# Graph-network kernel on one core: second pass on normalised rows, neighbour weights applied to its sums, nodes in runs of 32, and a range check or-ed chunk by chunk

## What was changed

Pass 2 now multiplies by `x1` itself, split with a fixed scale of 2^12, and `w_neigh_0` is applied to the sums of each group of 512 nodes: ScalarE copies them from PSUM, one product of 128x512 goes to a bank of its own, and VectorE adds the self part. A node's place is now partition x 32 + tile instead of tile x 128 + partition, so one partition's rows lie together in DRAM. The maximum over the partitions is found with one product of an all-ones matrix and a diagonal matrix, where there were a turn, a reduction and a spreading product. The norm of `w_neigh_0` is not loaded or computed any more. The check of the entries looks at each chunk (512 words) as it is cast. The held blocks of pass 2 have other places.

```diff
-C_STATS, C_STD, C_NORM, C_TURN, C_COPY, C_SMALL, C_SPLIT, C_SELF, C_COPY_RT = 0, 1, 1, 2, 3, 4, 5, 6, 7
-HELD_CHUNKS = {1: {6: 1}, 2: {0: 1, 3: 1, 6: 2}, 3: {0: 2, 3: 1, 6: 1, 7: 1}, 4: {0: 2, 3: 1, 6: 1, 7: 1},
-               5: {0: 2, 3: 1, 6: 1, 7: 1}, 6: {0: 2, 3: 1, 6: 1, 7: 1}, 7: {0: 2, 3: 1, 6: 1}}
+C_STATS, C_STD, C_NORM, C_SPLIT, C_TURN, C_COPY, C_SELF, C_COPY_RT = 0, 1, 1, 2, 2, 3, 4, 7
+HELD_CHUNKS = {1: {4: 1, 6: 1}, 2: {1: 1, 4: 1, 5: 1, 7: 1}, 3: {0: 1, 2: 1, 4: 1, 5: 1, 7: 1},
+               4: {0: 1, 2: 1, 4: 1, 5: 1, 7: 1}, 5: {0: 1, 2: 1, 4: 1, 5: 1, 7: 1},
+               6: {0: 1, 2: 1, 4: 1, 5: 1, 7: 1}, 7: {0: 1, 4: 1, 7: 1}}
...
-        by_node = lambda t: t.rearrange("(n p) d -> p n d", p=P)
+        by_node = lambda t: t.rearrange("(p n) d -> p n d", p=P)
...
-            sp.dma_start(turned[:, 0:D], wn0).then_inc(wn0_in, 16)
...
-            act.wait_ge(wn0_in, 16)
-            nc.scalar.activation(turned[:, D:2 * D], turned[:, 0:D], ACT.Square, accum_out=peaks[:, 15:16]).then_inc(act_chain, 1)
-            act.wait_ge(act_chain, 1)
-            nc.scalar.activation(bound[:, 1:2], peaks[:, 15:16], ACT.Sqrt, scale=float(D)).then_inc(bound_ready, 1)
...
+            def copy_neigh(g):
+                act.wait_ge(pass2_done, g + 1)
...
+                nc.scalar.activation(neigh_t[g % 2], ps[:, acc_bank(g), :], ACT.Copy).then_inc(neigh_ready, 1)
...
             def spread_peaks(count, n):
-                pe.wait_ge(row_ready, n)
-                pe.matmul(ps[:, MB, 0:count], ones[0:1, :], brow[0:1, 0:count], start=True, stop=True).then_inc(spread, 1)
+                pe.wait_ge(apart_ready, n)
+                pe.matmul(ps[:, MB, 0:count * P], ones[:], apart(n)[:, 0:count, :].rearrange("p k i -> p (k i)"),
+                          start=True, stop=True).then_inc(spread, 1)
...
-            def neighbour_product0(s):
+            def neighbour_product0(g):
+                pe.wait_ge(neigh_ready, g + 1)
...
+                pe.matmul(ps[:, MC, :], wn0t_sb[:], neigh_t[g % 2], start=True, stop=True).then_inc(nb_done, 1)
...
-                for t in range(GT):
-                    mm = pe.matmul(ps[:, MA, t * P:(t + 1) * P], turned[:, t * P:(t + 1) * P], wn0t_sb[:],
-                                   start=True, stop=True)
...
+            def look(n):
+                dve.wait_ge(cast_act, n + 1)
+                dve.wait_ge(cast_dve, n + 1)
...
+                nc.vector.tensor_tensor(seen, so_far, words[:, n * CHUNK_WORDS:(n + 1) * CHUNK_WORDS], ALU.bitwise_or
                                         ).then_inc(looked, 1)
...
             for s in range(GROUPS):
                 for c in range(CHUNKS):
...
+                    if n > 1:
+                        look(n - 1)
```

More of the change, by code:

```diff
@@ L110, in graph_layers @@
         bound = sb("bound", [P, 5], F32)
-        brow = sb("brow", [P, 4], F32)
+        widened = sb("widened", [P, 2], F32)
         clamped = sb("clamped", [P, 4], F32)
@@ L131, in graph_layers, with apart @@
         sums1 = ps[:, 0:2, :].rearrange("p b (t c) -> p (b t) c", t=2)
-        MA, MB = 2, 1
+        MA, MB, MC = 2, 1, 0
         def acc_bank(g):
-            return 3 + g if g < HELD else (0, 3, 4)[g - HELD]
-        P3_BANKS = (5, 6, 7, 0)
+            return 3 + g if g < HELD else 3 + g - HELD
+        P3_BANKS = (6, 7, 3, 4)
         g1 = xparts[:].bitcast(F32)
         hidden_t = (turned[:], hidden[:])
+        neigh_t = tuple(stage[:, SLOTS - 1, k * GW:(k + 1) * GW].bitcast(F32) for k in range(2))
         g1parts = stage[:].rearrange("p s c -> p (s c)").bitcast(F16)[:, 0:TILES * 2 * D].rearrange(
             "p (t d) -> p t d", t=TILES)
-        seen = stage[:, SLOTS - 1, :].bitcast(U32)
+        seen = hidden[:].bitcast(U32)
         words = a8[:].rearrange("p g t i -> p (g t i)").bitcast(U32)
+        def apart(n):
+            space = turned[:, 2 * D:4 * D] if n == 1 else hidden[:, 0:2 * D] if n == 2 else turned[:, 0:2 * D]
+            return space.rearrange("p (k i) -> p k i", k=2)
         x_in = [sem(f"x_in{q}") for q in range(4)]
-        wn0_in = sem("wn0_in")
         w_in = sem("w_in")
@@ L175, in graph_layers @@
         x1_stored = sem("x1_stored")
-        g0_done = sem("g0_done")
         rt_done = sem("rt_done")
         rt_copied = sem("rt_copied")
-        g0_hi = sem("g0_hi")
-        g0_lo = sem("g0_lo")
+        x1_hi = sem("x1_hi")
+        x1_lo = sem("x1_lo")
         pass2_done = sem("pass2_done")
+        neigh_ready = sem("neigh_ready")
+        nb_done = sem("nb_done")
         h1_summed = sem("h1_summed")
@@ L325, in copy_x1t, with split_x1 @@
                 nc.scalar.activation(turned[:], ps[:, MA, :], ACT.Copy).then_inc(x1t_ready, 1)
+            def split_x1(s):
                 act.wait_ge(x1_ready, s + 1)
                 act.dma_start(x1_nodes[:, s * GT:(s + 1) * GT, :], rows[:, s * GT:(s + 1) * GT, :]).then_inc(x1_stored, 16)
[L330 to L334, removed]
+                nc.scalar.activation(x1parts[:, s * GT:(s + 1) * GT, 0:D], rows[:, s * GT:(s + 1) * GT, :],
+                                     ACT.Copy, scale=X1_SCALE).then_inc(x1_hi, 1)
             def copy_rt(s):
@@ L345, in split_x @@
                                      ACT.Copy, scale=scale[:, 0:1]).then_inc(x_hi, 1)
-            for n in range(EARLY):
+            cast(0)
+            act.wait_ge(scale_ready, 1)
+            split_x(0)
+            for n in range(1, EARLY):
                 cast(n)
-            act.wait_ge(scale_ready, 1)
             for s in range(GROUPS):
                 for c in range(CHUNKS):
-                    if s == 0:
+                    if s == 0 and c:
                         split_x(c)
@@ L359, in _ @@
                             group_std(s - 1)
+                        if c == C_SPLIT:
+                            split_x1(s - 1)
                         if c == C_COPY:
                             copy_x1t(s - 1)
-                        if c == C_SPLIT:
-                            split_g0(s - 1)
                         if c == C_COPY_RT:
@@ L366, in _ @@
             group_std(GROUPS - 1)
+            split_x1(GROUPS - 1)
             copy_x1t(GROUPS - 1)
-            split_g0(GROUPS - 1)
             copy_rt(GROUPS - 1)
+            def copy_neigh(g):
+                act.wait_ge(pass2_done, g + 1)
+                if g == 0:
+                    act.wait_ge(cast_dve, NCHUNK)
+                if g >= 2:
+                    act.wait_ge(nb_done, g - 1)
+                nc.scalar.activation(neigh_t[g % 2], ps[:, acc_bank(g), :], ACT.Copy).then_inc(neigh_ready, 1)
             def relu_h1(g):
@@ L375, in relu_h1 @@
                     act.wait_ge(rt_done, GROUPS)
-                elif g > 1:
+                elif g == 1:
+                    act.wait_ge(looked, NCHUNK + 1)
+                else:
                     act.wait_ge(g1u_done, g - 1)
@@ L390, in split_g1 @@
                                      ACT.Copy, scale=scale[:, col:col + 1]).then_inc(g1_hi, 1)
-            relu_h1(0)
-            for g in range(1, LAST):
+            copy_neigh(0)
+            copy_neigh(1)
+            for g in range(HELD):
                 relu_h1(g)
-                copy_g1(g - 1)
-            copy_g1(LAST - 1)
+                if g + 2 < HELD:
+                    copy_neigh(g + 2)
+                if g:
+                    copy_g1(g - 1)
+            copy_g1(HELD - 1)
+            for g in range(HELD, LAST):
+                copy_neigh(g)
+                relu_h1(g)
+                copy_g1(g)
             act.wait_ge(scale_ready, 2)
@@ L399, in _ @@
             for g in range(LAST):
+                if g == HELD:
+                    copy_neigh(LAST)
                 split_g1(g, 2)
@@ L464, in turn_x1, with self_product0 @@
                 mm.then_inc(x1_turned, 1)
-            def neighbour_product0(s):
+            def neighbour_product0(g):
+                pe.wait_ge(neigh_ready, g + 1)
+                if g == 0:
+                    pe.wait_ge(pass1_read, GROUPS)
+                else:
+                    pe.wait_ge(h1_summed, g)
+                pe.matmul(ps[:, MC, :], wn0t_sb[:], neigh_t[g % 2], start=True, stop=True).then_inc(nb_done, 1)
+            def self_product0(s):
                 pe.wait_ge(x1t_ready, s + 1)
@@ L517, in _ @@
                         turn_x1(s - 1)
-                    if s and c == C_SMALL:
-                        neighbour_product0(s - 1)
                     if s and c == C_SELF:
@@ L523, in _ @@
             ready = [b for b in held_rest if b[1] < GROUPS - 1]
-            third = -(-len(ready) // 3)
-            for b in ready[:third]:
+            for b in ready[:-2]:
                 pass2_block(*b)
             turn_x1(GROUPS - 1)
[L528 to L532, removed]
-            self_product0(GROUPS - 1)
[L534 to L543, removed]
+            pass2_block(*ready[-2])
+            self_product0(GROUPS - 1)
+            pass2_block(*ready[-1])
```

(126 more changed lines are left out.)

59 lines of the change are left out of this document (12 added, 47 removed).

## What the kernel has to compute

```python
a   = adj.astype(x.dtype)
x1  = layernorm(x + (x + a @ x))
h1  = relu(x1 @ w_self_0.T + (a @ x1) @ w_neigh_0.T)
h2  = relu(h1 @ w_self_1.T + (a @ h1) @ w_neigh_1.T)
out = layernorm(x1 + h2)
```

## Baseline

| | before |
|---|---|
| median of 3 runs | 408.66 us |
| the profiled execution's own time | 409.87 us |
| its span in the profile | 408.1 us |
| TensorE (PE) busy | 375.8 us (92%) |
| VectorE (DVE) busy | 237.3 us (58%) |
| ScalarE (ACT) busy | 114.6 us (28%) |
| mean DMA rate | 187 GB/s |
| mean granted clock of TensorE | 0.993 of full speed |

### Profiler output for the unedited kernel

One profiled execution on the slowest core, in us unless ns is written; L12 is line 12 of the kernel. 1 busy time (PEld: TensorE's weight loads), 2 busy tenths in 40 slices (PEclk: granted clock), 3 DMA queues, 4 the chain that ended last, 5 costly groups with the idle time before them and its releaser, 6 DMA issues.

```text
span 408.1 us, 7144 instructions
## 1 busy us (share of the span) xinstructions
PE 375.8 (92%) x2816; PEld 279.6 (69%) x2816; DVE 237.3 (58%) x683; ACT 114.6 (28%) x165; POOL 0.9 (0%) x8
## 2 busy tenths in 40 slices
PE   0496899999999999999999999999999999999992
PEld 0284667667587776867854764554888888888882
DVE  3755445262442625336242588834369999999985
ACT  1763345344344354253311311014110000001000
POOL 0000000000000000000000000000000000000000
PEclk9998999999999999999999999999999999999998
DMA  9999998999899897997500000000330000100010
GB/s 252 399 413 360 349 389 343 413 328 373 317 364 414 328 391 302 373 382 307 221 26 0 2 2 0 0 2 0 104 104 27 2 28 26 29 2 27 27 34 22
DMA packets 23536, 76.28 MB, mean 187 GB/s; under 512 B 1488, under 2 KB 14288, under 8 KB 15312
## 3 DMA queue, kind: packets, MB, share of 16 engines
q1 hardware_dynamic: 19280, 73.73, 47.7%
q10 hardware_dynamic: 4224, 2.10, 1.7%
HBM read 71.63 MB, written 4.19 MB: 186 GB/s over the span
## 4 chain that ended last, share of the span: by engine, by line
PE 79%; DMA 9%; DVE 7%; ACT 2%; SPq 2%; issue 1%; DVEq 0%
PE ps L562 27%; PE ps L488 24%; PE ps L452 20%; DMA stage<-in_adj_t 9%; PE ps L505 4%; PE ps L479 2%; PE ps L472 1%; ACT a L313 1%; DVE rows L691 1%; DVE a L655 1%; DVE stats L667 1%; SPq L237 1%; DVE rows L663 1%; PE ps L463 1%; DVE rows L664 1%
## 5 line engine op out<-in xcount | busy, mean ns | idle before, releaser
L452 PE MATMUL ps<-xparts,a 128*128 128x256 f16 x1024 | 122.1, 277 | 11.4 <-ACT a L313 4.5
L452 PEld LDWEIGHTS ps<-xparts,a 128*128 128x128 fp8e4 x1024 | 100.4, 99 | 34.2 <-ACT a L313 9.6
L488 PE MATMUL ps<-a,gparts 128*128 128x512 fp8e4 x512 | 116.4, 379 | 0.0
L562 PE MATMUL ps<-stage,a 128*128 128x256 f16 x1024 | 112.8, 273 | 0.3 <-DVE rows L815 0.3
L562 PEld LDWEIGHTS ps<-stage,a 128*128 128x128 fp8e4 x1024 | 99.8, 98 | 12.8 <-DVE rows L815 0.6
L488 PEld LDWEIGHTS ps<-a,gparts 128*128 128x128 f16 x512 | 49.8, 98 | 55.7 <-issue 3.1
L313 ACT ACTIVATE a<-stage 128x1024 fp8e4<-128x1024 int32 x64 | 67.0, 1053 | 47.8 <-DMA stage<-in_adj_t 47.8
L655 DVE CAST a<-stage 128x1024 fp8e4<-128x1024 int32 x64 | 43.6, 688 | 61.7 <-DMA stage<-in_adj_t 61.3
L815 DVE SCALAR_TENSOR_TENSOR rows<-ps,inv,rows 128x128 f32<-128x128 f32 x128 | 44.5, 348 | 4.1 <-PE ps L562 4.0
L407 ACT ACTIVATE std<-mv,cols 128x1 f32<-128x1 f32 x32 | 9.4, 294 | 95.8 <-DVE mv L828 95.8
L649 DVE TENSOR_TENSOR stage<-stage,a 128x2048 uint32<-128x2048 uint32 x14 | 32.1, 2291 | 0.2
(11 more groups left out here) (65 smaller groups left out, 193.6 us busy)
## 6 DMA issues: line engine op xcount, KB each, us to landing
stage<-in_adj_t SPq DMA_DIRECT2D x64, 1024.0 KB, 6.9
rows<-in_x SPq DMA_DIRECT2D x4, 512.0 KB, 5.6
x_dram<-rows ACTq DMA_DIRECT2D x8, 256.0 KB, 9.6
out<-rows SPq DMA_DIRECT2D x7, 256.0 KB, 2.3
out<-rows SPq DMA_DIRECT2D x4, 64.0 KB, 1.9
w1t_sb<-in_w_t SPq DMA_DIRECT2D x1, 128.0 KB, 9.8
turned<-in_wn SPq DMA_DIRECT2D x1, 64.0 KB, 5.7
wn0t_sb<-in_wn_t SPq DMA_DIRECT2D x1, 64.0 KB, 10.2
```

The lines of the kernel that those rows point to most:

```text
L452: mm = pe.matmul(sums1[:, t, :], a8[:, s, j, t * P:(t + 1) * P], xparts[:, j, :], start=(j == 0 and t % 2 == 0), stop=(j == TILES - 1), sk ...
L488: mm = pe.matmul(ps[:, acc_bank(g), :], gparts[:, j, part * D:(part + 1) * D], a8[:, g, j, :], start=(first and j == jg * GT and part == 0 ...
L562: mm = pe.matmul(ps[:, P3_BANKS[t % 4], part * 2 * D:(part + 1) * 2 * D], a8[:, t // GT, j, (t % GT) * P:(t % GT + 1) * P], g1parts[:, j, ...
```

## On the chip

The edit cost 1.2% of the run time.

The kernel is slower. The median of four executions of each went from 408.40 us (407.86 to 409.12) to 412.67 us (411.57 to 414.99); the ratio is 1.0116, with a 95% interval of 1.0074 to 1.0158. The spans of the two profiled executions are 408.1 and 411.2 us.

The account below looks back on a forecast made before the run. TensorE was taken to bound the kernel, busy 375.8 of 408.1 us. The terms -2.3 - 1.5 + 1 - 0.5 + 0.5, about -3 us, and a little for lighter stores gave 405.2 us, 8 in 10 between 401.8 and 408.6 us.

Parts of the forecast that it names:

- The step that failed: Looks leave pass 3 for the chunk stream: 63 x 0.6 us, about 36 us of VectorE's free time, no term in the sum.
- The way to slower that was named: At seven group changes, looks delay VectorE's normalising; TensorE waits 1 us or more each, about 412 us; slower: 0.12.
- lighter stores of `x1`: Stores of x1: a little more saving, beyond the sum of about -3 us.
- an earlier start of pass 1: At the start: pass 1 begins about 3.5 us earlier, of which 2 to 2.5 us last; -2.3 us in the sum.
- one more held block in group 1: From 24 to 60 us, where TensorE rests 6 us: it takes up to 1.5 us of that.
- The load of `x`: At the start: with one partition's rows together, it ends about 2 us sooner, and the chunks behind it too.
- The block that group 2 lost in front: Before group 2's first chunk: losing this held block costs up to about 1 us.
- The neighbour product: On TensorE: as long as before and only moves, with no term in the sum.
- The new waits around the sums of pass 2: Around the neighbour sums and at the start of pass 3: new waits may cost 0.5 us.
- The products for the scales: On TensorE: the turns of the peaks leave, wider spreads come, about 0.5 us less.

## Afterwards

### Why the prediction was wrong

The forecast was 405.2 us, 3 us faster than before; the kernel took 412.67 us, 1.16% slower (0.74 to 1.58%). Of the 7.5 us between them the looks are some 4.5 us. The rest is a gain that did not appear: with the looks left out, the kernel took 1.0007 (0.9985 to 1.0029) of the time before, where 3 us less would be 0.993.

**Main cause: the looks in front of the casts at the changes of groups.** A look is the or-ing of one chunk's words on VectorE that the change put behind each cast of a chunk; before, longer looks stood behind pass 1. With the looks left out of the changed kernel it took 409.33 us, 1.0007 of the kernel before; with all of them in place but none behind the first four chunks of a group it took 407.98 us, 0.9973 (0.9941 to 1.0004); and the kernel before with nothing changed but a look behind each cast, in place of the longer ones, took 413.26 us, 1.0107 (1.0065 to 1.0149). VectorE works its instructions off in order. When a group of pass 1 is done, it must read the sums, take statistics and normalise, and chunks that have landed wait behind this for their cast: at the change to group 3 the second chunk had landed by 83.9 us, when ScalarE cast its half, and VectorE cast the other half at 86.67 us. A look of 0.68 us in front of each such cast made the first late cast 0.6 us later and the second 1.2 us later. A slot is reloaded only after its cast, and there are three slots, so the delay reaches the loads behind: the waits of TensorE for casts were 10.6 us with the looks and 5.3 us without, and pass 1 ended 5.8 us later. From 100 to 200 us TensorE rested 3.8 us, in waits of the length of one look (0.59 us, at four changes of groups) or two (1.20 us). The Trainium skill, in "PSUM — Partial Sum Buffer", section "Engine vs sequencer instructions", calls the queues of ScalarE and VectorE strict first in, first out; the trace agrees, with the two looks at 86.09 and 89.18 us standing before casts whose chunks had landed.

**The step that failed** was the one that booked the looks as costing VectorE about 36 us "in time that it has free", and so nothing. The work was sized a little low, at a quarter of a long look, 0.57 us; it was 63 looks of 0.68 us, some 43 us. VectorE had that time, as a sum: it was 61% busy from 100 to 200 us even with them. But free time of an in-order engine is only free where it lies. It lay at chunks 4 to 7 of a group, while the engine waited for landings, and not at chunks 1 to 3, where the casts already stood behind the normalising. With the same looks at chunks 4 to 7 only, pass 1 ended at 200.3 us instead of 205.5 us. What was booked at nothing measured 1.07% (0.65 to 1.49%) when the looks were put alone into the kernel before, some 4.4 us. TensorE was busy throughout this stretch before, so its profile did not show how little the casts had to spare.

**The way to slower that was named** came close in time, about 412 us, and had the right engine, but only part of the mechanism. It said that TensorE would wait at group changes for the normalised sums. Waits for the read sums came at three changes and not at seven: they rose from 1.7 to 5.0 us, and just as much (5.0 us) with the looks left out, so the looks did not make them. From group 4 on one held block in front was enough. The waits for casts, which it did not name, rose from 6.1 to 10.6 us. A chance of 0.12 for slower was too small for a path whose own sum was larger than the gain.

**The gain that did not appear.** The terms of the sum add to -2.8 us; the 0.7 us from there to the forecast were put down to lighter stores of `x1`, which no run measured alone. The two terms that were to save most were an earlier start of pass 1 (2.3 us) and one more held block in group 1 (1.5 us). In the medians nothing of the 3 us showed once the looks were left out; the profiled execution of that run, its fastest, had a span 2.7 us below that of the kernel before. What took the gain in the others stays open; two parts of it are seen in the traces.

**The start.** Pass 1 was to start 3.5 us earlier, with 2.3 us of it lasting; it started 2.7 us earlier. The load of `x` was to end 2 us sooner and ended 0.7 us sooner. Its requests took 1.8 instead of 3.6 us to issue, but the adjacency chunks were then issued at 2.6 us and shared the DMA engines with it. The first chunk was cast 0.85 us earlier (11.68 against 12.53 us), so little was gained there. TensorE reached group 1 4.3 us earlier than before, at 34.8 us, and group 2 only 1.1 us earlier, at 60.6 us: the lead was gone within one group of late casts. With the looks left out group 2 was reached at 58.4 us, 3.4 us earlier than before. Of either lead 1.1 us is the neighbour product that group 1 no longer holds.

**The held blocks.** One more block in group 1 was to save 1.5 us of waits. No saving shows: from 24 to 60 us TensorE rested 8.5 us instead of 6.0 us, and 7.4 us with the looks left out. The block that group 2 lost in front was priced at up to about 1 us; the wait there was 1.65 us. The same wait came at the change to group 3, which the sum left out: the new list has a place there, but no block is ready for it. Together they made 3.3 us more of waits for the read sums. (In both kernels 28 blocks stand between the chunks, 224 of the 512 products of pass 2, and not 29, since a place without a ready block stays empty.) With the old places the changed kernel took 411.26 us (1.0055, 1.0025 to 1.0086), which does not tell the two lists apart.

**The neighbour product** "only moves": that held. Back between the chunks, pass 1 ended 6.1 us later and pass 3 started at the same time within 0.2 us. That run was 1.4 us faster than the changed kernel by the medians and 0.8% by the ratio, and what lies between the two is not explained. With the product left out of the kernel before, the time fell by 3.0 to 7.5 us, of the 7.5 us that it took of TensorE, so a part of it may have lain hidden between the chunks there, and would be a part of the missing gain; that is not shown. The new waits around the sums of pass 2 came to 0.7 us, where 0.5 us was forecast for them and for the start of pass 3; waits of 0.6 us before the products of the second layer went. The products for the scales got shorter as forecast, by 1.0 us behind pass 1 where 0.5 us was put for all.

What the rest of the change is worth without the loss is small: with all looks moved to chunks 4 to 7 it stood at 0.9973 of the kernel before, an interval that just includes no difference.

### What to carry to other kernels

Before filling an engine's idle time, ask what stands behind the new instruction in its queue and whether that is late already. Where the engine also hands buffers back to a load, as with the three slots here, its lateness can come back a buffer or two later, as another engine's wait for a landing. The place in the order decides: 62 looks of 0.68 us cost 1.1% behind every cast, and nothing that could be measured in the second half of each group, where the engine waited for landings anyway.

Cutting work into pieces does not by itself help. The Trainium skill says in "Perfetto Trace Analysis", section "Optimizing Scalar/DVE Operations", that where these engines are not saturated but cause bubbles on others, breaking up instructions may let work finish sooner. Here the looks were broken up, from 2.29 to 0.68 us, and moved into the stretch of the casts, and TensorE's idle time before the products of pass 1 grew from 11.4 to 18.6 us. With short looks in both cases, the place alone took it back to 13.1 us.

### What the runs showed of the hardware

The load of `x` in pieces of 512 bytes ran at 300 GB/s from 3 to 9 us, with the DMA engines busy all the time (the profile's sum gives a share of 1.16); with the rows of a partition together, and the first chunks mixed in, the same window moved 368 GB/s. In the two windows, first before, then after, the DMA share and rate stand last:

```profile
3.00:9.00 6.00, 0.00 (x0) 0.00 (x0) 3.39 (x3) 0.00 (x0) 0.00 (x0) 1.00 1.16 300
```

```profile
3.00:9.00 6.00, 0.00 (x0) 0.00 (x0) 3.54 (x3) 0.00 (x0) 0.00 (x0) 1.00 0.97 368
```

The stores of `x1` (256 KB each) took 4.5 us at the median from issue to landing in pieces of 2 KB, 9.6 us in pieces of 512 bytes. Neither shortened the kernel by what can be measured: with the looks moved out of the way as well, it stood within 0.6% of the kernel before.

A product of float32 128x512 with one weight matrix costs TensorE nearly as much as four of 128x128 with four: eight groups took 7.20 us against 7.47 us, counted from start to next start.
